# One visit per chunk for a linear attention's products on TensorE, and a reordered start

## The chip, the cores and the metric

One NeuronCore of a Trainium2 chip runs the whole kernel. The metric is the device time of one execution in microseconds. Engines are named as in the profile: PE is TensorE (PEld its weight loads), DVE is VectorE, ACT is ScalarE, POOL is GpSimd, SP is SyncE, which here only issues DMAs.

## What is computed

One transformer layer on x of 16 sequences of 512 tokens with 128 features, all in float32: a causal attention without softmax, in which q and k carry position angles, then a gate and two layer norms; then a mixture of experts (8 experts, top 2, with a capacity) beside a shared FFN, and a last layer norm. Cut to what matters:

```python
q = silu(x @ Wq); k = silu(x @ Wk); v = x @ Wv          # 16 heads of 8 features
q = concat([q * cos(ang), q * sin(ang)]); k = the same  # ang = theta[head] * position
energy = einsum('bhnd,bhmd->bhnm', q, k) * tril(ones)   # no softmax
out = einsum('bhnm,bhmd->bhnd', energy, v) @ Wo
out = out * sigmoid(x @ G1 @ G2)
x = layernorm(x + layernorm(out) * gamma + beta)
xn = x * rsqrt(mean(x * x)); top 2 of softmax(xn @ router_w.T), slots per expert up to the capacity
shared = (silu(x @ sg) * (x @ su)) @ sd                 # 128 -> 1024 -> 128
x = layernorm(x + shared + routed)
```

## The kernel before

The kernel is written engine by engine: each engine has its own program, whose order is fixed by hand, and semaphores order them against each other (`need(engine, semaphore, value)` waits for a value). Products that have to be exact to float32 are made of three faster ones (`three`: high times high, high times low, low times high), for which each operand is split into a high and a low part, on ACT and DVE for x, on DVE or POOL for weights.

**Three stages.** Stage 1 takes the sequences one after another, in steps b = -1 to 17: step b does the attention of sequence b, the projections of sequence b + 1 (`project`, and the transposes of x before it), the gate and first norm of sequence b - 1, and the routing of sequence b - 2. Steps 2 to 11 also do one shared FFN each: eight *pairs* (`shared_pair`, a gate product and an up product of 128x512, L1199 to L1201 in the profile), spread over the step, and the down projection (`shared_down`, L1314) at the beginning of the next step. ACT applies silu to the gate bank (L635), DVE multiplies with the up bank (`shared_hidden`, L889). There is one gate bank and one up bank, so that pair f + 1 waits for both. Steps 12 to 15 have no pairs. Stages 2 and 3 (experts, last sums) aren't touched.

**The attention of one sequence** is done in 4 chunks of 128 tokens, each in two halves (blocks of 64 tokens). Since there is no softmax, what lies more than a block back is carried by a state: k transposed times v, summed up block after block (`state`, PE, L1258, bank SBK), masked to the blocks of the diagonal of heads by DVE (L869, tile SM). Inside a block the energies are computed (`energies`, PE, L1239), masked causally on DVE (L863, tile EM, one instruction for each half of the heads), and multiplied with the values (in `attend`, L1282, on PE tiles of 64x32); the carried part is q times the masked state (L1277). The output of a chunk gathers in bank OB, and ACT copies it out (L615).

PE's `part(c, s)` is one *visit*: with s = 0 the energies of chunk c, the state of its first block, then carried part and attention of the first block of chunk c - 1; with s = 1 the state of the second block, then carried part and attention of the second block of chunk c - 1. Between the two visits of a chunk stand other products: after `part(0, 0)` half of the down projection and x's transposes, after `part(1, 0)` pair 0, after `part(2, 0)` pair 2, after `part(3, 0)` pair 5 and k's transposes. The state of block k has to wait until DVE has masked that of block k - 1 (it adds in the same bank). The second block's attention waits for the first one's (`pe_av0`). DVE's `mask(b, par, c, i)` masks the energies of half i of the heads, and the state of block 2c + i.

Queries are needed by head, with zeros between (tile QM); SP issues 16 DMAs from QT to QM per step (L355), and QM is cleared once at the beginning. VP, the values, has zeros in it too.

**The start.** DVE computes the table of sines and cosines from iota (POOL), theta (loaded) and one ACT instruction (Sin, L667); it also splits Wq, Wk and Wv. All loads of constants share one semaphore, `ld_w`. PE multiplies G1 by G2 (L1195). POOL makes masks and iotas, clears VP, QM and `empty` (L489 to L496), adds beta to x (`xb`, L520), splits the shared FFN's weights (L526, L528) in step 0 and writes `empty` to the experts' rows in HBM.

The lines which set the visits, in PE's program:

```python
need(pe, v_S, NS * b + k)                  # state: the one before is masked
need(pe, pe_av0, 4 * b + c + 1)            # attend, s = 1: the first block's is done
```

## Time and profile before

| | us |
|---|---|
| three runs: median (lowest to highest) | 1016.05 (1013.9 to 1021.47) |
| the profiled execution, its own time | 1007.74 |
| its span, first to last instruction | 1005.8 |
| PE busy in the span | 917.2 (91%) |
| DVE busy | 588.1 (58%) |
| ACT busy | 306.1 (30%) |
| POOL busy | 383.9 (38%) |
| mean granted clock of PE | 0.952 of 2.4 GHz |

Busy times overlap, so they don't add up to the span. A row of the timeline gives start and duration, engine and line, the instruction, output tile <- inputs with shapes, how many it stands for, and in brackets the idle time of the engine before it with what ended it. Matmuls are pipelined: their shown durations overlap, and what one costs PE is the distance from its start to the next one's. The start of an instruction on one engine can so be compared with that of another. A float32 product stands as two instructions in the trace.

### The profile page before, as it was taken

What the parts mean: (1) busy time and instruction counts of PE and PEld (TensorE: products, weight loads), DVE (VectorE), ACT (ScalarE), POOL (GpSimd) and SP (SyncE); (2) the same over time, 40 slices, a digit from 0 to 9 for tenths busy, and PEclk for the clock granted to TensorE, in tenths of its full rate; (3) what the DMA queues carried; (4) which work ended last, traced back from release to release, by engine and by line L of the source; (5) the groups of instructions that cost most, each with busy time, mean ns of one, the idle gap of its engine ahead of it and who ended that gap; (6) DMA issues with size and microseconds to landing.
All of it is one profiled execution on the core that took longest, in us unless ns stands there. A gap on an engine that the chain in (4) does not pass through costs nothing.

```text
span 1005.8 us, 25643 instructions
## 1 busy us (share of the span) xinstructions
PE 917.2 (91%) x10102; PEld 750.6 (75%) x10102; DVE 588.1 (58%) x1915; ACT 306.1 (30%) x664; POOL 383.9 (38%) x397
## 2 busy tenths in 40 slices
PE   0599999999999999999999999757999999999993
PEld 0476777778777787877778667646999999997883
DVE  7537667574765757566584667743333344338784
ACT  0222323232322313223231222011333343335453
POOL 9002040322404132240413443454355555537554
PEclk9879999999999999999999778768999999999997
DMA  3142420211202122120212222102233221127753
GB/s 105 23 153 63 141 81 20 68 36 52 73 24 77 23 66 47 41 75 24 69 23 69 69 58 51 41 12 77 71 99 104 101 90 61 51 63 228 231 190 105
DMA packets 89607, 76.79 MB, mean 76 GB/s; under 512 B 15572, under 2 KB 73227, under 8 KB 89489
## 3 DMA queue, kind: packets, MB, share of 16 engines
q1 hardware_dynamic: 81680, 59.24, 20.5%
q0 software_dynamic: 7808, 15.93, 4.6%
q8 instruction: 80, 1.31, 0.6%
q14 instruction: 39, 0.31, 0.1%
HBM read 32.93 MB, written 36.98 MB: 70 GB/s over the span
## 4 chain that ended last, share of the span: by engine, by line
PE 63%; DVE 22%; issue 6%; POOL 3%; DMA 2%; ACT 2%; SPq 1%; DVEq 0%; POOLq 0%; ACTq 0%
PE bank L1314 8%; PE bank L1486 7%; PE bank L1199 7%; PE bank L1201 5%; PE bank L1200 5%; PE bank L1258 5%; PE bank L1282 5%; PE energy_banks L1239 4%; PE energy_banks L1199 3%; DVE he L889 2%; PE energy_banks L1200 2%; PE energy_banks L1201 2%; PE bank L1531 2%; PE bank L1277 2%; DVE EM L863 2%
## 5 line engine op out<-in xcount | busy, mean ns | idle before, releaser
L542 POOL DMA_INDIRECT dispatched_rows<-x,slot x128 | 127.3, 995 | 58.8 <-issue 38.3
L1081 DVE TENSOR_TENSOR he<-sq,bank 128x512 f32<-128x512 f32 (+1 forms) x96 | 57.5, 599 | 111.3 <-PE bank L1201 75.2
L863 DVE TENSOR_TENSOR EM<-energy_banks,causal 128x512 f32<-128x512 f32 x128 | 87.6, 685 | 42.2 <-PE energy_banks L1239 42.2
L567 POOL DMA_INDIRECT expert_rows<-VP,goal_i x80 | 78.1, 977 | 88.6 <-DVE goal_i L1059 57.4
L515 POOL TENSOR_TENSOR rr<-vq,minus_half 128x8 f32<-128x8 f32 x16 | 26.2, 1637 | 213.6 <-DVE vq L1006 213.6
L889 DVE TENSOR_TENSOR he<-sf,bank 128x512 f32<-128x512 f32 x88 | 60.4, 686 | 78.8 <-PE bank L1201 61.0
L1199 PE MATMUL bank<-xgT_hi,ws_hi 128*128 128x512 f32 x216 | 97.2, 450 | 9.5 <-DVE he L889 7.5
L635 ACT ACTIVATE sf<-bank 128x512 f32<-128x512 f32 x88 | 52.7, 599 | 142.2 <-PE bank L1201 142.2
L1258 PEld LDWEIGHTS bank<-VP,Kt 64*128 64x128 f32 x448 | 61.9, 198 | 39.4 <-issue 37.3
L1314 PE MATMUL bank<-sd_s,he 128*128 128x128 f32 x704 | 84.2, 278 | 7.4 <-DVE he L889 7.4
L1314 PEld LDWEIGHTS bank<-sd_s,he 128*128 128x128 f32 x704 | 80.2, 192 | 10.4 <-DVE he L889 9.5
L1282 PE MATMUL bank<-EM,VP 64*32 64x64 f32 x4096 | 87.6, 226 | 0.0
L1200 PE MATMUL bank<-xgT_lo,ws_hi 128*128 128x512 f32 x216 | 86.5, 400 | 0.0
L1201 PE MATMUL bank<-xgT_hi,ws_lo 128*128 128x512 f32 x216 | 86.4, 400 | 0.0
L511 POOL TENSOR_TENSOR rs<-ve,minus_half 128x4 f32<-128x4 f32 x16 | 16.6, 1041 | 175.8 <-DVE ve L944 175.8
L1239 PE MATMUL energy_banks<-QM,KT 64*64 64x256 f32 x1024 | 75.1, 411 | 8.9 <-DVE EM L863 6.4
L1258 PE MATMUL bank<-VP,Kt 64*128 64x64 f32 x448 | 77.8, 297 | 0.9 <-DVE SM L869 0.9
L1486 PE MATMUL bank<-KT,he 128*128 128x128 f32 x640 | 74.0, 275 | 0.0
L733 ACT ACTIVATE sq<-energy_banks 128x512 f32<-128x512 f32 (+1 forms) x96 | 50.6, 527 | 75.7 <-PE energy_banks L1201 72.6
L1282 PEld LDWEIGHTS bank<-EM,VP 64*32 64x32 f32 x4096 | 66.2, 111 | 9.1
L1486 PEld LDWEIGHTS bank<-KT,he 128*128 128x128 f32 x640 | 72.8, 192 | 0.1
L1199 PE MATMUL bank<-xgT_hi,we_hi 128*128 128x512 f32 (+1 forms) x160 | 63.8, 399 | 7.9 <-DVE xgT_lo L836 7.4
(194 smaller groups left out, 1815.6 us busy)
## 6 DMA issues: line engine op xcount, KB each, us to landing
QM<-QT SPq DMA_DIRECT2D x256, 32.0 KB, 2.0
expert_rows<-zeros SPq DMA_DIRECT2D x16, 512.0 KB, 4.0
QM<-expert_rows SPq DMA_DIRECT2D x32, 256.0 KB, 3.5
QM<-x_rows SPq DMA_DIRECT2D x25, 256.0 KB, 3.0
dispatched_rows<-empty POOLq DMA_DIRECT2D x8, 650.0 KB
QM<-dispatched_rows SPq DMA_DIRECT2D x8, 650.0 KB
xin<-in_x SPq DMA_DIRECT2D x16, 256.0 KB
out_x<-QM SPq DMA_DIRECT2D x16, 256.0 KB, 2.5
```

The costliest lines, as they stand in the source:

```text
L542: g.indirect_dma_start(out=xg_d, out_offset=bass.IndirectOffsetOnAxis(ap=slot[:, par, j:j + 1], axis=0), in_=x1[:, par, j % NC, :], in_off ...
L567: g.indirect_dma_start(out=yd_d, out_offset=bass.IndirectOffsetOnAxis(ap=goal_i[:, par, t:t + 1], axis=0), in_=ye[:, par, t, :], in_offset ...
L863: v.tensor_tensor(EM[:, c % 2, i], EB2[:, i].rearrange("p (h n) -> p h n", h=8), causal[:].unsqueeze(1).broadcast_to([P, 8, T]), ALU.mult) ...
L889: v.tensor_tensor(hs[:, f], sf[:, f % 2], UB[:], ALU.mult).then_inc(v_h, 1)
L1199: t.matmul(dst, w_hi, x_hi, start=True, stop=False)
L1200: t.matmul(dst, w_hi, x_lo, start=False, stop=False)
L1201: return t.matmul(dst, w_lo, x_hi, start=False, stop=True)
L1239: ins = t.matmul(EB2[T * s:T * (s + 1), r, 256 * t2:256 * t2 + 256], KT[rows, par, t2, P * c + T * s:P * c + T * (s + 1)], QM[rows, par, c ...
L1258: ins = t.matmul(SBK[:, T * half:T * half + T], Kt[tok, par, c, P * half:P * half + P], v_rows(par, c, half, tok), start=(k == 0 and half ...
L1282: ins = t.matmul(OB[32 * j:32 * j + 32, tok], VP[keys, par, c, 32 * h:32 * h + 32], EM[keys, c % 2, h % 8 // 4, h // 8 * 4 + h % 4], start ...
L1314: ins = t.matmul(UB[:, P * c:P * (c + 1)], hs[:, f, P * c:P * (c + 1)], sd_s[:, f], start=(f == 0), stop=(f == 7))
L1486: ins = t.matmul((OB, SBK)[hp][:, P * c:P * (c + 1)], he[:, hp, f, P * c:P * (c + 1)], wd[:, par, f], start=(f == 0), stop=(f == 3))
```

## The change

On PE, `part(c, s)` becomes `part(c)`: the two visits are one, in the order energies, state of the first block, carried parts of both blocks of the chunk before, attention of both, state of the second block. `attend` is split in two functions, `carried` and `attend`, with other start flags. What stood between the visits now stands behind. On DVE, `mask(b, par, c)` masks both halves of the energies and then the first block's state; the second block's is masked by `prefix(b, 2c + 1)`, which stands where the second mask stood, and in chunk 3 there is none. At the start: loads are in another order, with semaphores of their own for Wq and Wk (`ld_q`), theta (`ld_t`), and G1, G2, Wv (`ld_g`); PE transposes x first and multiplies G1 by G2 behind that, into the other bank; the cast of `before` comes at the end of DVE's chain; ACT clears the first half of VP and all of QM with copies of zeros; POOL makes the iota and `bits` first, and clears the second half of VP and `empty` only after the sine (`c_sin`); and POOL's split of the shared weights moves from step 0 to step 1.

```diff
-            for dst, src in [(sq[:, 0], wqk), (sq[:, 1, 0:D], wvg), (g1t_s, g1t), (g2_s, g2), (wo_s[:], wo),
...
+            sp.dma_start(sq[:, 0], wqk).then_inc(ld_q, 16)
+            sp.dma_start(theta_s[:], theta).then_inc(ld_t, 16)
+            for dst, src in [(g1t_s, g1t), (g2_s, g2), (sq[:, 1, 0:D], wvg)]:
+                sp.dma_start(dst, src).then_inc(ld_g, 16)
+            for dst, src in [(bet[:], beta.rearrange("(o d) -> o d", o=1).broadcast_to([P, D])), (wo_s[:], wo), (rwt_s[:], rwt),
...
                     if b == -1:
-                        sp.wait_ge(c_pool, 22)
+                        sp.wait_ge(z_qm, 2)
...
-            g.memset(VP[:, 0], 0.0).then_inc(c_pool, 1)
-            g.memset(VP[:, 1], 0.0).then_inc(c_pool, 1)
-            g.memset(QM[:, 0], 0.0).then_inc(c_pool, 1)
-            g.memset(QM[:, 1], 0.0).then_inc(c_pool, 1)
...
+            gp.wait_ge(c_sin, 1)
+            g.memset(VP[:, 1], 0.0).then_inc(c_pool, 1)
+            g.memset(empty[:], 0.0).then_inc(c_pool, 1)
...
-                if b == 0:
+                if b == 1:
 
                     gp.wait_ge(s_ld, 48)
...
+            def clear(t, count):
+
+                return a.activation(t.rearrange("p (a n) -> p a n", n=P), zeros[:].unsqueeze(1).broadcast_to([P, count // P, P]), ACT.Copy)
+            clear(VP[:, 0].rearrange("p c n -> p (c n)"), 4 * 512).then_inc(z_vp, 1)
...
-            dve.wait_ge(c_pool, 18)
+            dve.wait_ge(c_pool, 5)
             link(v.tensor_reduce(cosine[:], bits[:], AX.X, ALU.add))
-            link(v.tensor_copy(before[:], before_f))
...
-            def mask(b, par, c, i):
+            def mask(b, par, c):
 
                 if within(b, 0, B - 1):
...
+                    for i in (0, 1):
+                        need(dve, pe_E, 8 * b + 2 * c + i + 1)
+                        need(dve, pe_av, 4 * b + c - 1)
+                        v.tensor_tensor(EM[:, c % 2, i], EB2[:, i].rearrange("p (h n) -> p h n", h=8),
+                                        causal[:].unsqueeze(1).broadcast_to([P, 8, T]), ALU.mult).then_inc(v_mask, 1)
+                    prefix(b, 2 * c)
+
+            def prefix(b, k):
+
+                if within(b, 0, B - 1) and k < NS:
+                    need(dve, pe_S, NS * b + k + 1)
+                    need(dve, pe_av, 4 * (b - 1) + (k + 1) // 2 + 1)
+                    v.tensor_tensor(SM[:, k], SBK[:, 0:128], headmask[:].rearrange("p t n -> p (t n)"),
+                                    ALU.mult).then_inc(v_S, 1)
...
-                mask(b, par, 1, 0)
+                mask(b, par, 1)
                 shared_hidden(b, 0)
-                mask(b, par, 1, 1)
+                prefix(b, 3)
                 shared_hidden(b, 1)
...
-                def attend(b, par, c, s):
+                def carried(b, par, c, s):
 
                     if s == 0:
                         need(pe, a_out, 4 * b + c)
-                        need(pe, v_S, NS * b + 2 * c)
+                    k = 2 * c + s
+                    need(pe, v_S, NS * b + k)
...
-                def part(c, s):
+                def part(c):
 
                     if core:
-                        if s == 0:
-                            energies(c)
-                        state(c, s)
-                    if c > 0 and core:
-                        attend(b, par, c - 1, s)
-                    elif c == 0 and back:
-                        attend(b - 1, 1 - par, 3, s)
+                        energies(c)
+                        state(c, 0)
+                    if (c > 0 and core) or (c == 0 and back):
+                        of = (b, par, c - 1) if c > 0 else (b - 1, 1 - par, 3)
+                        for do in (carried, attend):
+                            for s in (0, 1):
+                                do(*of, s)
+                    if core:
+                        state(c, 1)
...
-                part(0, 0)
+                part(0)
                 shared_down((0, 1))
...
-                part(0, 1)
                 shared_down((2, 3))
...
-                part(1, 0)
+                part(1)
                 shared_pair(0)
-                part(1, 1)
                 shared_pair(1)
```

**What stands where.** PE, step 4, from the first block's attention of chunk 2's first visit to behind its second visit, before the change (L1199 to L1201 are a pair's products, L1258 the state, L1277 carried parts, L1282 attention):

```order
L1282 MATMUL bank<-EM,VP 32x64 x16
L1199 MATMUL bank<-xgT_hi,ws_hi 128x512
L1200 MATMUL bank<-xgT_lo,ws_hi 128x512
L1201 MATMUL bank<-xgT_hi,ws_lo 128x512
L1199 MATMUL bank<-xgT_hi,ws_hi 128x512
L1200 MATMUL bank<-xgT_lo,ws_hi 128x512
L1201 MATMUL bank<-xgT_hi,ws_lo 128x512
L1258 MATMUL bank<-VP,Kt 128x64 x2
L1277 MATMUL bank<-QT,SM 64x64 x2
L1282 MATMUL bank<-EM,VP 32x64 x16
L1199 MATMUL bank<-xgT_hi,ws_hi 128x512
L1200 MATMUL bank<-xgT_lo,ws_hi 128x512
```

And PE at the same place after the change (there L1249 are energies, L1268 the state, L1282 carried parts, L1297 attention, L1210 to L1212 a pair):

```order
L1249 MATMUL energy_banks<-QM,KT 64x256 x8
L1268 MATMUL bank<-VP,Kt 128x64 x2
L1282 MATMUL bank<-QT,SM 64x64 x4
L1297 MATMUL bank<-EM,VP 32x64 x32
L1268 MATMUL bank<-VP,Kt 128x64 x2
L1210 MATMUL bank<-xgT_hi,ws_hi 128x512
L1211 MATMUL bank<-xgT_lo,ws_hi 128x512
L1212 MATMUL bank<-xgT_hi,ws_lo 128x512
L1210 MATMUL bank<-xgT_hi,ws_hi 128x512
L1211 MATMUL bank<-xgT_lo,ws_hi 128x512
L1212 MATMUL bank<-xgT_hi,ws_lo 128x512
L1210 MATMUL bank<-xgT_hi,ws_hi 128x512
```

The state of the second block stands last in the visit, both carried parts and both attentions are together, and pair 2 is followed by pair 3 at once.

DVE, from the scaling of x1 at the end of a step to the split of x at the beginning of the next, before (L889 is the hidden tile of pair 7, L863 masks energies, L869 a state):

```order
L906 TENSOR_SCALAR x<-s,mv,rr 128x128 x4
L908 TENSOR_SCALAR x<-x 128x4
L889 TENSOR_TENSOR he<-sf,bank 128x512
L863 TENSOR_TENSOR EM<-energy_banks,causal 128x512
L869 TENSOR_TENSOR SM<-bank,headmask 128x128
L920 TENSOR_TENSOR xgT_lo<-bank,xgT_hi 128x512
L863 TENSOR_TENSOR EM<-energy_banks,causal 128x512
L869 TENSOR_TENSOR SM<-bank,headmask 128x128
```

And DVE after the change (L908 is the hidden tile, L879 masks energies, L888 a state):

```order
L925 TENSOR_SCALAR x<-s,mv,rr 128x128 x4
L927 TENSOR_SCALAR x<-x 128x4
L908 TENSOR_TENSOR he<-sf,bank 128x512
L879 TENSOR_TENSOR EM<-energy_banks,causal 128x512 x2
L888 TENSOR_TENSOR SM<-bank,headmask 128x128
L939 TENSOR_TENSOR xgT_lo<-bank,xgT_hi 128x512
L888 TENSOR_TENSOR SM<-bank,headmask 128x128
```

Both halves' energies and the first state now stand ahead of x's split, the second state behind it.

POOL, from the clear of VP to the split in step 1, after the change (L500 and L501 are the clears behind the sine, L527 and L529 the split of the shared weights):

```order
L500 MEMSET VP 128x2048
L501 MEMSET empty 128x1300
L503 MEMSET empty 128x10
L521 TENSOR_TENSOR xb<-xin,bet 128x512 x2
L535 DMA dispatched_rows<-empty 128x1300 x4
L512 TENSOR_TENSOR rs<-ve,minus_half 128x4
L516 TENSOR_TENSOR rr<-vq,minus_half 128x8
L521 TENSOR_TENSOR xb<-xin,bet 128x512
L527 CAST ws_hi<-he 128x1024
L529 TENSOR_TENSOR ws_lo<-he,ws_hi 128x1024
L527 CAST ws_hi<-he 128x1024
L529 TENSOR_TENSOR ws_lo<-he,ws_hi 128x1024
```

Before the change the four instructions of the split stood behind the two of `xb`, ahead of the first `dispatched_rows`, and QM's clears between VP's and that of `empty`.

## Rows read from the trace of the kernel before

**Rows 1.** Busy time by stage: stretch and length, PE, PEld, DVE, ACT, POOL, PEclk, DMA.

```profile
0.00:45.20 45.20, 11.57 (x39) 8.61 (x39) 32.41 (x24) 8.14 (x16) 25.97 (x39) 0.96 0.22 65
133.80:547.00 413.20, 406.50 (x5240) 325.30 (x5239) 258.27 (x886) 116.35 (x258) 116.39 (x108) 1.00 0.19 52
```

**Rows 2.** Timeline and one stretch's DVE time: the start.

```profile
5.55 11.38 DVE L819 CAST before<-wv 128x128 bf16<-128x128 f32 x1
18.77 1.63 DVE L825 TENSOR_TENSOR we_lo<-sq,we_hi 128x512 fp32r<-128x512 f32 x1
...
27.65:35.85 8.20, 7.88 (x10) 1.00 0.00 0
...
35.84 1.06 ACT L667 ACTIVATE table<-table 128x1024 f32<-128x1024 f32 x1 [2.98 <-DVE table L842]
37.02 1.29 DVE L856 TENSOR_TENSOR QT<-sq,table 128x512 f32<-128x512 f32 x2 [1.22 <-ACT table L667]
45.20 1.67 PE L1239 MATMUL energy_banks<-QM,KT 64*64 64x256 f32 x16 [2.43 <-DMA QM<-QT]
```

**Rows 3.** Timeline of PE, a step with pairs: chunk 1's second visit.

```profile
281.90 0.40 PE L1201 MATMUL bank<-xgT_hi,ws_lo 128*128 128x512 f32 x1
282.23 0.66 PE L1258 MATMUL bank<-VP,Kt 64*128 64x64 f32 x4
282.81 0.34 PE L1277 MATMUL bank<-QT,SM 128*64 128x64 f32 x4
283.08 0.65 PE L1282 MATMUL bank<-EM,VP 64*32 64x64 f32 x32
283.66 0.51 PE L1199 MATMUL bank<-xgT_hi,ws_hi 128*128 128x512 f32 x1
284.00 0.40 PE L1200 MATMUL bank<-xgT_lo,ws_hi 128*128 128x512 f32 x1
284.24 0.39 PE L1201 MATMUL bank<-xgT_hi,ws_lo 128*128 128x512 f32 x1
```

**Rows 4.** Timeline of PE, step 15: the two attentions of a chunk, nothing between.

```profile
639.54 0.65 PE L1282 MATMUL bank<-EM,VP 64*32 64x64 f32 x32
640.37 0.34 PE L1277 MATMUL bank<-QT,SM 128*64 128x64 f32 x4 [0.18 <-PE bank L1282]
```

**Rows 5.** Timeline of PE: from pair 6's end to pair 7's up product.

```profile
306.14 0.40 PE L1201 MATMUL bank<-xgT_hi,ws_lo 128*128 128x512 f32 x1
306.54 0.51 PE L1199 MATMUL bank<-xgT_hi,ws_hi 128*128 128x512 f32 x1
...
307.39 0.50 PE L1199 MATMUL bank<-xgT_hi,ws_hi 128*128 128x512 f32 x1
```

**Rows 6.** Timelines of PE and DVE: chunk 0 of a step with pairs.

```profile
267.90 3.84 PE L1314 MATMUL bank<-sd_s,he 128*128 128x128 f32 x32 [0.66 <-DVE he L889]
268.37 0.28 DVE L869 TENSOR_TENSOR SM<-bank,headmask 128x128 f32<-128x128 f32 x1
```

**Rows 7.** Timeline of DVE: hidden tiles 5 and 6 of a step with pairs.

```profile
303.22 0.69 DVE L889 TENSOR_TENSOR he<-sf,bank 128x512 f32<-128x512 f32 x1
306.64 0.69 DVE L889 TENSOR_TENSOR he<-sf,bank 128x512 f32<-128x512 f32 x1
```

**Rows 8.** Timeline of steps 1 and 2, and POOL's time in one stretch of the start.

```profile
75.17 0.66 PE L1346 MATMUL bank<-ident,xin 128*128 128x128 f32 x4
77.33 0.47 PE L1199 MATMUL bank<-xgT_hi,we_hi 128*128 128x512 f32 x1
98.03 2.05 DVE L906 TENSOR_SCALAR x<-s,mv,rr 128x128 f32<-128x128 f32 x4 [1.16 <-POOL rr L515]
...
19.80:27.40 7.60, 7.41 (x5) 1.00 0.00 0
```

**Rows 9.** Timeline of PE: the energies at the beginning of step 14.

```profile
590.34 1.09 PE L1239 MATMUL energy_banks<-QM,KT 64*64 64x256 f32 x16 [1.77 <-DVE EM L863]
```

More of the change, by code:

```diff
@@ L842, in _ @@
             link(v.tensor_scalar(table[:], table[:], -PI_IN, None, ALU.max))
+            dve.wait_ge(c_pool, 21)
+            link(v.tensor_copy(before[:], before_f))
             def turn(f, fp, i):
@@ L1192, in _ @@
             t = nc.tensor
-            pe.wait_ge(ld_w, 9 * 16)
-            t.matmul(PB[0][:, 0:D], g1t_s, g2_s, start=True, stop=True).then_inc(c_g, 1)
             pe.wait_ge(c_id, 2)
```

122 lines of the change are left out of this document (60 added, 62 removed).

## The prediction

> **What bounds the kernel now.** I read the table of busy time by stage first, then the timeline of each place in which the change acts. In the first 45.20 us TensorE works for 11.57 us: everything waits for a chain of constants. From 133.80 to 547.00 us TensorE is busy for 406.50 of 413.20 us at a granted clock of 1.00 (2.4 GHz): whatever costs TensorE's time there costs the kernel's [rows 1]. That is most of the ten steps (b = 2 to 11) that carry the shared FFN's eight pairs. The four steps after them carry none and leave TensorE some room; what follows isn't touched.
>
> **The beginning.** VectorE's cast of `before` is its second instruction and lasted 11.38 us, while GpSimd cleared VP, QM and `empty`. The argument of the sine was ready at 35.8, the sine ran at 35.84, Q was turned from 37.02 on, and the first energies came at 45.20 [rows 2]. In the changed kernel ScalarE clears QM and half of VP, the cast stands at the chain's end, and Wq with Wk, and theta, have load semaphores of their own.
>
> I work out the new chain from VectorE's own rows. The first two loads should land near 5 us, and GpSimd's short constants end near 6.2 (both estimates, from the order of issue). So the high part of Wq, Wk ends near 6.3, its low part near 7.0, that of x near 7.7. What is left is one link after another: three small ones 0.9, two tables 0.8, then what took from 27.65 to 35.85 before, 8.2 us with 0.7 for x's low part in it, so 7.5 [rows 2], and the cast 0.2. That is 9.4 us, to 17.1. The sine takes 1.07 with its start, to 18.3. Two turns (1.29) take it to 19.7. From their end at 38.31 to 45.20 the copies took 6.9: energies at 26.6. ScalarE's clears are hidden: by the sine's 1.06 us for 1024 columns each half of QM costs at most 4.2 us, and both end near 16, before the sine. Were they late by 5 us, so would be the copies.
>
> One thing isn't in the trace: the end of the sine now releases GpSimd's clears of VP's other half and of `empty` at the same moment as VectorE's turns, products of two SBUF operands. Those 3,348 columns take about 2.9 us, by the 13,588 that went with the cast's 11.38. A product of that kind beside GpSimd's arithmetic took 1.63 us instead of some 0.7 [rows 2]. The bounds are 0 and 2.9 us of waiting; I take the middle, 1.5. Energies then start at 28.1: **-17 us**, bounds -20 and -12 (the last with the loads late too).
>
> The Trainium skill (SBUF — State Buffer, "Who interferes with whom") says that a VectorE instruction with two SBUF inputs contends with a GpSimd instruction that reads SBUF, not with one that only writes it. By that the two clears hold back no turn, and this term is -18.5. The row of 1.63 us agrees for the reading case; no row here shows the writing one.
>
> **The steps with pairs: what the join removes and adds.** A chunk's second visit took TensorE from 282.23 to 283.66, 1.43 us: state 0.58, carried part 0.27, attention 0.58. It began 0.33 after the pair's last product, where such products follow each other by 0.23 (entry 0.10); the next pair's second product came 0.34 after its first (exit 0.11). So 1.64 us go [rows 3]. In their place come 0.24 (carried part, without a change of shape), 0.58 (second attention), 0.58 (state, now last), and a wait: the second attention needs the first one finished. That wait stands once in the trace where the second visit follows the first at once: 639.54 to 640.37 is 0.83 for 0.58 of work, so 0.25 [rows 4]. Sum 1.65: the join by itself gains nothing, since the old order hid that wait under a pair.
>
> The pair that stood between the visits now touches the next one. Pairs 6 and 7 do that before: the gate product starts 0.40 after the last up product instead of 0.23, its second comes 0.11 late as after any stop, and the up product starts at 307.39 instead of 307.34, with a stop's 0.10 again [rows 5]: 0.17 + 0.11 + 0.05 + 0.10 = 0.43 us. ScalarE has to read the gate bank and VectorE the up bank, and only a visit covered that. Chunks 1 and 2: 2 x 0.43 = **+0.86 us a step**.
>
> Chunk 0. Before, VectorE finishes the last hidden tile, masks one half, then at 268.37 its state; TensorE, which had stood 0.66 us for the hidden tile, goes into the down projection at 267.90 [rows 6]. Now the second state stands ahead of the down projection, and needs the other half masked (0.60, the mask's start to start) and then the first state (0.28): 268.37 + 0.60 + 0.28 = 269.25, with 0.58 of state 269.9. That is 2.0 late, and the 1.43 + 0.10 of the old visit go: **+0.47**. Behind the wait stand, on TensorE, the down projection and x's transposes.
>
> Chunk 3 has no last state. TensorE gets to pair 5 later by 0.24 + 0.25 + 0.58 = 1.07, and saves 0.85 afterwards. VectorE's hidden tile 5 (303.22) follows TensorE and becomes 304.3. From it to hidden tile 6 VectorE took 3.4 us, 0.6 of it the mask that is gone: 307.1 for 306.64, and pair 7 waits for that tile [rows 7]. I take **+0.42**.
>
> A step: 0.86 + 0.47 + 0.42 = 1.75; ten: **+17.5 us**. Bounds: +8 (the wait half hidden, VectorE catching up in chunks 0 and 3) and +26 (both half as dear again).
>
> The Trainium skill (TensorEngine Tiling (Array Packing), "Key Properties") says that a change of tiling mode drains TensorE. The joined visit makes three changes fewer a chunk, which speaks for it; but the rows hold that price already, 0.10 and 0.11 at the rims and 0.03 inside.
>
> **The steps without pairs.** In steps 0, 1 and the first part of 2, x's transposes now stand behind both halves of the visit, and the split of x on ScalarE and VectorE, which the second half covered, is bare. At step 1 transposes at 75.17 led to a projection at 77.33, just when x's low part was there [rows 8]; behind the joined visit the transposes are at 76.9 and 2.1 us more make nearly 78.8: +1.4. At step 0, where the second state waits for both masks, it is +1.6; the joins' own waits add 0.6. In step 2 VectorE scales x1 (98.03) ahead of the masks, so the second state waits until 102.2, and the projection is 2.2 late. Sum **+5.8**.
>
> GpSimd's split of the shared weights (7.6 us in four instructions [rows 8]) moves from the beginning to step 1, behind the moments. There it meets VectorE's scaling, which already took 2.05 us beside one GpSimd instruction, and ends near 107.5, about when step 2's pair 0, which needs it, comes. Behind a held scaling stand both masks and the second state. Bounds 0 and 7; I take **+2.5**, since few of VectorE's instructions there have both operands in SBUF.
>
> Steps 12 to 15: TensorE stood 1.77 us before the energies, for a mask that VectorE made after the moments [rows 9]. That goes; but the next step's masks still come after the routing, and the second state waits for them. Chunks 1 and 2 pay 0.2 each, the rest wins about 0.2: **+1**, bounds -2 and +4.
>
> **Sum.** -17 + 17.5 + 5.8 + 2.5 + 1 = +9.8 us on the profiled 1007.74 (its span 1005.8): 1017.5. The median of the runs is 1016.05, 0.8% above that execution; I add the same difference to it: **1026 us**.
>
> **The rivals.**
> - *The join is nearly free, so the kernel is faster.* The end of the first attention is hidden by the loads of the second, and VectorE catches up in chunks 0 and 3. Then a step costs the two touching pairs, 0.86, less 0.35 for the shapes: 0.5, ten steps 5. With -19 at the start, +4 in steps 0 to 2 and -1 later it is -11, 1005 us. For it: VectorE is idle for 37% of those steps [rows 1]. Against it: the 0.25 of [rows 4], and the 0.66 that TensorE already stands at the place that matters [rows 6]. It decides below 0.8 us a step. Chance 0.11.
> - *The beginning gives only 10.* Casts and scalings, the kind held for 11.38 us, meet GpSimd's short constants, the clears hold both turns, and ScalarE's second clear is late: energies at 35. Then +16.8, 1033 us. For it: the cast [rows 2]; against it: GpSimd has nothing to do from 6 us to the sine. Chance 0.15.
> - *The moved split of the weights costs its upper bound*, by holding the scaling and pair 0: +7 for +2.5: 1030.5 us. For it: 2.05 us for the scaling [rows 8]; against it: the split is over before the step's later masks. Chance 0.14.
> - The forecast: 0.60.
>
> **How the numbers follow.** A measurement of this kernel tells about 1% (10 us) from no change, and the forecast stands at that edge. Of its 0.60 I give 0.22 to slower by over 1% and 0.38 to within; of the second and third 0.23 to slower and 0.06 to within; the first is at -1.1%, so faster by over 1%. Slower 0.45, same 0.44, faster 0.11. The range goes from -5 us to +20: 1011 to 1036.
>
> **What would show it.** The first energies at 26 to 30 us; the cast of `before` under 0.5 us; between the same rows of two steps with pairs 1.4 to 2.1 us more than before; in front of chunk 0's second state a wait for VectorE's state mask; 0.25 us between the two attentions; a gap before the gate product of pairs 1 and 3. The forecast is wrong if such a step grows by less than 0.8 us, or if the energies start after 34.

## The result and the profile after

The changed kernel takes **1042.1 us** (median of 10 runs, 1031.3 to 1054.7), the kernel before on the same chip 1015.8 (10 runs): ratio 1.028, 95% interval 1.022 to 1.034. It is slower by 2.8%, where 1% was forecast, and lies outside the range (1011 to 1036). The profiled execution took 1042.35 us, its span is 1040.4, 34.6 more than that of the one before. The medians differ by 26.3 only: the profiled execution of the kernel before was 8 us under its median, so some 8 of the 34.6 us belong to that execution and not to the change. (All ratios leave disturbed executions out, so a ratio can differ from the quotient of two medians.)

Busy time by stage of the kernel after: stretch and length, then PE, PEld, DVE, ACT, POOL, each with its number of instructions, then PEclk, DMA share, GB/s.

```profile
0.00:140.00 140.00, 112.19 (x1412) 83.23 (x1413) 74.22 (x196) 41.56 (x80) 36.01 (x57) 0.83 0.33 99
140.00:540.00 400.00, 386.19 (x4791) 306.54 (x4790) 239.80 (x820) 106.96 (x246) 96.49 (x91) 0.97 0.17 46
540.00:640.00 100.00, 90.40 (x1295) 71.31 (x1293) 59.38 (x235) 21.09 (x56) 35.31 (x33) 0.85 0.21 53
640.00:740.00 100.00, 76.79 (x766) 59.07 (x765) 51.28 (x248) 14.52 (x35) 44.31 (x44) 0.66 0.19 55
```

The same stretches, without that of the steps with pairs, in the kernel before:

```profile
0.00:140.00 140.00, 102.78 (x1365) 76.29 (x1366) 88.39 (x195) 33.85 (x77) 41.45 (x56) 0.93 0.31 94
540.00:640.00 100.00, 93.92 (x1564) 71.51 (x1556) 68.21 (x294) 21.84 (x60) 36.34 (x34) 0.86 0.20 51
640.00:740.00 100.00, 78.17 (x527) 65.19 (x516) 46.73 (x179) 24.66 (x48) 48.75 (x49) 0.81 0.20 63
```

The column to read is PEclk, the mean granted clock of TensorE as a share of 2.4 GHz. In the steps with pairs it was 1.00 [rows 1] and is 0.97; from 640 to 740 us it was 0.81 and is 0.66. The forecast has no term for it.

**The beginning** went a little better than forecast. Timeline of DVE, POOL and PE:

```profile
16.08 0.23 DVE L857 CAST before<-wv 128x128 bf16<-128x128 f32 x1
17.27 1.29 DVE L871 TENSOR_TENSOR QT<-sq,table 128x512 f32<-128x512 f32 x2 [0.96 <-ACT table L678]
17.19 1.80 POOL L500 MEMSET VP<- 128x2048 f32 x1 [10.98 <-ACT table L678]
18.93 1.19 POOL L501 MEMSET empty<- 128x1300 f32 x1
```

The cast takes 0.23 us for 11.38 [rows 2], the two turns of Q their 1.29 although GpSimd clears VP beside them, and the first energies come at 25.40 for 45.20: -19.8 (forecast -17).

**A step with pairs.** The energies open each chunk's visit. Timeline of PE, chunks 0 to 3 of step 5 and chunk 0 of step 6, first of the kernel before, then of the one after:

```profile
221.20 1.09 PE L1239 MATMUL energy_banks<-QM,KT 64*64 64x256 f32 x16
234.92 1.09 PE L1239 MATMUL energy_banks<-QM,KT 64*64 64x256 f32 x16
244.21 1.09 PE L1239 MATMUL energy_banks<-QM,KT 64*64 64x256 f32 x16
255.44 1.09 PE L1239 MATMUL energy_banks<-QM,KT 64*64 64x256 f32 x16
264.72 1.09 PE L1239 MATMUL energy_banks<-QM,KT 64*64 64x256 f32 x16
```

```profile
223.29 1.09 PE L1249 MATMUL energy_banks<-QM,KT 64*64 64x256 f32 x16
237.31 1.09 PE L1249 MATMUL energy_banks<-QM,KT 64*64 64x256 f32 x16
246.99 1.09 PE L1249 MATMUL energy_banks<-QM,KT 64*64 64x256 f32 x16
258.50 1.09 PE L1249 MATMUL energy_banks<-QM,KT 64*64 64x256 f32 x16
268.01 1.09 PE L1249 MATMUL energy_banks<-QM,KT 64*64 64x256 f32 x16
```

The differences are 13.72, 9.29, 11.23, 9.28 before and 14.02, 9.68, 11.51, 9.51 after: chunk 0 costs 0.30 more, then 0.39, 0.28, 0.23, in all 1.2 us. But step 4, just ahead, took 47.5 (175.83 to 223.29). There the rows of chunk 0's visit, from its second attention on, and the same state one step later read:

```profile
178.68 0.65 PE L1297 MATMUL bank<-EM,VP 64*32 64x64 f32 x32 [0.20 <-PE bank L1297]
180.34 0.66 PE L1268 MATMUL bank<-VP,Kt 64*128 64x64 f32 x4 [1.02 <-DVE SM L888]
180.93 5.47 PE L1330 MATMUL bank<-sd_s,he 128*128 128x128 f32 x32
...
227.81 0.66 PE L1268 MATMUL bank<-VP,Kt 64*128 64x64 f32 x4 [1.03 <-DVE SM L888]
```

and the stretches of 2 us over those of step 4:

```profile
180.00:182.00 2.00, 1.66 (x13) 1.59 (x14) 0.29 (x2) 0.00 (x0) 1.39 (x3) 1.00 0.74 204
182.00:184.00 2.00, 2.00 (x12) 2.00 (x12) 0.00 (x0) 0.00 (x0) 1.70 (x2) 0.51 1.05 277
184.00:186.00 2.00, 2.00 (x13) 2.00 (x13) 0.00 (x0) 0.00 (x0) 1.39 (x3) 0.64 0.20 71
```

TensorE waits 1.02 us for VectorE's state mask, right behind its thin products (carried parts and attention, on tiles of 128x64 and 64x32 of the array); then the granted clock falls to its lower level, 1.2 GHz, for 3.4 us, and the first half of the down projection takes 5.47 us for 3.84 [rows 6]. It falls once more behind chunk 1's visit, at 195.7, where TensorE has not waited. This repeats in every second step. The steps between have the same visits and the same wait (1.03 us at 227.81) without any fall, so the wait alone doesn't bring one.

Over steps 3 to 11, from the energies of chunk 1 of step 3 to those of step 12, before and then after,

```profile
147.57 0.66 PE L1239 MATMUL energy_banks<-QM,KT 64*64 64x256 f32 x8
539.71 0.86 PE L1239 MATMUL energy_banks<-QM,KT 64*64 64x256 f32 x10
145.17 0.88 PE L1249 MATMUL energy_banks<-QM,KT 64*64 64x256 f32 x12
560.20 0.88 PE L1249 MATMUL energy_banks<-QM,KT 64*64 64x256 f32 x12
```

the kernel after is 22.9 us longer: nine times 1.15 (a step's growth where the clock stays at 1.00) make 10.4 us, and 12.5 are clock. The trace has nine falls there, 30.7 us at 1.2 GHz, and none before.

The Trainium skill (TensorE: Matmul & The Clock Gate, "Terms") puts the price of low time at half its length when the clock is halved. By that it would be 15.4 us, an estimate from that page. These rows give less, 12.5.

Where the time went, from the profiled executions, after minus before:

| stretch | forecast | profiles |
|---|---|---|
| up to the first energies | -17 | -19.8 |
| from there to chunk 1 of step 2 | +8.3 | +14.1 |
| from there to chunk 1 of step 12 | +17.5 | +26.2 |
| from there to the end | +1 | +14.1 |
| sum | +9.8 | +34.6 |

The third line hardly changes between executions: steps 3 to 11 took 392.0 to 392.2 us in all six profiles of kernels with two visits, and 415.0 and 415.1 in those of the changed kernel and of the join alone. The second and the fourth also change from one execution to another: the run `e11_cast_late` below changes only one cast at the beginning, and its profile (of an execution of 1022.3 us) has 4.8 and 11.6 us more in them than the one before.

### The profile page after: what moved, and what is told of

Same layout as the page of the kernel before. It is cut to its first block, busy times and chain, and to the rows that moved or that the text cites. A ratio compares the mean times of both kernels' runs of the same rounds, so it can differ in the third digit from the quotient of the medians.

```text
span 1040.4 us, 25584 instructions
## 1 busy us (share of the span) xinstructions
PE 946.8 (91%) x10102; PEld 772.5 (74%) x10102; DVE 574.5 (55%) x1915; ACT 309.1 (30%) x667; POOL 372.7 (36%) x394
## 3 DMA queue, kind: packets, MB, share of 16 engines
q1 hardware_dynamic: 81680, 59.24, 19.8%
## 4 chain that ended last, share of the span: by engine, by line
PE 70%; DVE 17%; issue 6%; POOL 2%; DMA 2%; ACT 1%; SPq 1%; DVEq 0%; POOLq 0%; ACTq 0%
PE bank L1210 8%; PE bank L1330 8%; PE bank L1507 7%; PE bank L1212 7%; PE bank L1211 7%; PE bank L1268 6%; PE bank L1297 5%; PE energy_banks L1249 5%; PE energy_banks L1210 2%; PE energy_banks L1211 2%; PE energy_banks L1212 2%; DVE EM L879 2%; PE bank L1552 2%; DVE he L908 2%; PE bank L1393 2%
## 5 line engine op out<-in xcount | busy, mean ns | idle before, releaser
L1210 PE MATMUL bank<-xgT_hi,ws_hi 128*128 128x512 f32 x216 | 100.7, 466 | 13.2 <-DVE he L908 9.4
L908 DVE TENSOR_TENSOR he<-sf,bank 128x512 f32<-128x512 f32 x88 | 60.2, 684 | 91.5 <-PE bank L1212 60.9
L516 POOL TENSOR_TENSOR rr<-vq,minus_half 128x8 f32<-128x8 f32 x16 | 26.2, 1637 | 231.2 <-DVE vq L1021 231.2
L879 DVE TENSOR_TENSOR EM<-energy_banks,causal 128x512 f32<-128x512 f32 x128 | 82.2, 683 | 43.0 <-PE energy_banks L1249 43.0
L1268 PEld LDWEIGHTS bank<-VP,Kt 64*128 64x128 f32 x448 | 65.0, 207 | 55.0 <-issue 28.1
L1268 PE MATMUL bank<-VP,Kt 64*128 64x64 f32 x448 | 81.3, 307 | 21.4 <-DVE SM L888 21.4
L1297 PE MATMUL bank<-EM,VP 64*32 64x64 f32 x4096 | 89.3, 229 | 6.8 <-PE bank L1297 2.1
L1330 PE MATMUL bank<-sd_s,he 128*128 128x128 f32 x704 | 92.5, 296 | 0.8 <-DVE he L908 0.8
L1330 PEld LDWEIGHTS bank<-sd_s,he 128*128 128x128 f32 x704 | 89.6, 210 | 2.0 <-DVE he L908 1.3
L1212 PE MATMUL bank<-xgT_hi,ws_lo 128*128 128x512 f32 x216 | 89.5, 414 | 0.0
L1211 PE MATMUL bank<-xgT_lo,ws_hi 128*128 128x512 f32 x216 | 89.2, 413 | 0.0
L1297 PEld LDWEIGHTS bank<-EM,VP 64*32 64x32 f32 x4096 | 67.6, 113 | 22.3 <-PE bank L1297 17.7
L1249 PE MATMUL energy_banks<-QM,KT 64*64 64x256 f32 x1024 | 77.6, 423 | 2.4 <-DMA QM<-QT 2.2
L1210 PEld LDWEIGHTS bank<-xgT_hi,ws_hi 128*128 128x128 f32 x216 | 42.7, 198 | 48.5 <-DVE he L908 22.8
```

What stands on the lines that cost most here:

```text
L879: v.tensor_tensor(EM[:, c % 2, i], EB2[:, i].rearrange("p (h n) -> p h n", h=8), causal[:].unsqueeze(1).broadcast_to([P, 8, T]), ALU.mult) ...
L908: v.tensor_tensor(hs[:, f], sf[:, f % 2], UB[:], ALU.mult).then_inc(v_h, 1)
L1210: t.matmul(dst, w_hi, x_hi, start=True, stop=False)
L1211: t.matmul(dst, w_hi, x_lo, start=False, stop=False)
L1212: return t.matmul(dst, w_lo, x_hi, start=False, stop=True)
L1249: ins = t.matmul(EB2[T * s:T * (s + 1), r, 256 * t2:256 * t2 + 256], KT[rows, par, t2, P * c + T * s:P * c + T * (s + 1)], QM[rows, par, c ...
```

## The experiments

**What each half of the change does**, with four chunks in two visits or in one (short name "joined"). In these kernels, `JOIN` names the chunks whose two visits are one; a sketch of the edits:

```
# new start only: the changed kernel with
+JOIN = ()                 # part(c, 0) and part(c, 1), with the other products between
# split back, besides:
-if b == 1:                # POOL's split of the shared weights
+if b == 0:
# join only: the kernel before (its loads, constants and split) with
+JOIN = (0, 1, 2, 3)       # part(c, 0) does all, in the order of the changed kernel
```

New start, two visits, split in step 1:

> The new order of loads and constants with the split of the shared weights in step 1, and the visits as before the change (two a chunk, the pairs between). Theory A (the joined visit costs the time, two thirds of it by stretches of granted clock near 0.5 that begin with its wait for VectorE's state mask; the beginning gains near 20 us): energies of step 0 at 25 to 26 us, steps 3 to 12 at 43.5 to 43.6 us each with the granted clock at 1.00 from 150 to 540 us, and 1000 to 1008 us against some 1016 of the kernel before. Rival B (what costs is the moved start: GpSimd's split in step 1 and the low clock of step 0): the steps with pairs still cost 43.55, but the gain of the start is given back by the energies of step 3, and the time is 1012 to 1020 us. Rival C (the changed start shifts the clock's pattern in the steps with pairs too): low stretches there without any joined visit, over 1020 us.

Join only:

> The old order of loads and constants, and the joined visits. Theory A: energies of step 0 at 45.2 us, each step with pairs 44.7 us where the clock stays at 1.00 and 47.5 where it falls, some 46 on the mean (+23 us over steps 3 to 11), steps 12 to 17 longer by another 10 to 14, and 1045 to 1060 us. Rival B (the joined visit costs only its mechanics, 1.2 to 1.8 us a step, and the moved start has set off the clock): 44.7 in every step, clock at 1.00, 1025 to 1035 us.

New start, two visits, split in step 0:

> As the first, with GpSimd's split of the shared weights back in step 0. Theory A: the scaling of x1 in step 1 (5.67 us in the changed kernel) is back near 2 us, energies of step 3 4 to 7 us earlier than in the first, 995 to 1003 us. Rival B (the split costs nothing where it stands, the low clock of steps 0 to 2 takes the time): same as the first within 2 us. Rival C (back in step 0 the split holds VectorE or ScalarE beside the new chain, and the energies of step 0 or the projection of step 1 are later): slower than the first by 2 us or more.

Measured: 1000.0 us (ratio 0.988, 0.984 to 0.991), **1061.0** (1.049, 1.045 to 1.052) and **994.8** (0.982, 0.979 to 0.986). Stretch 140 to 540 us of the first and of the second:

```profile
140.00:540.00 400.00, 394.01 (x5066) 314.93 (x5067) 253.40 (x873) 114.68 (x257) 108.80 (x100) 1.00 0.19 49
```

```profile
140.00:540.00 400.00, 384.73 (x4797) 305.18 (x4796) 239.68 (x833) 105.90 (x245) 104.85 (x98) 0.97 0.18 49
```

Theory A held in the main three times. The second lies 1 us above its span; the third lies 0.2 below its own, and its energies of step 3 come 10.8 us earlier than the first's, not 4 to 7, of which the end keeps only a part. The join alone brings the low clock, with the old start as with the new: nine falls in steps 3 to 11 in both. The start is worth 1.2%, and 1.8% with the split left in step 0: the moved split costs 0.5%, 5.3 us. The scaling of x1 in step 1 shows where; timeline of DVE and POOL of the first kernel:

```profile
79.24 5.66 DVE L924 TENSOR_SCALAR x<-s,mv,rr 128x128 f32<-128x128 f32 x4 [1.16 <-POOL rr L517]
79.17 1.27 POOL L522 TENSOR_TENSOR xb<-xin,bet 128x512 f32<-128x512 f32 x1
80.38 1.03 POOL L528 CAST ws_hi<-he 128x1024 fp32r<-128x1024 f32 x1
```

It takes 5.66 us; with the split in step 0 it is 2.04.

**Is it the wait?** Four products are put into chunk 0's wait, or behind it, in steps 3 to 12:

```
 if core:
+    if c == 0 and within(b, 3, FIRST_LATE + 2):
+        need(pe, s_w, 4)
+        for n in range(4):
+            t.matmul(PB[1][:], ws_hi[:, 0, 0:P], ws_hi[:, 0, 0:512], start=True, stop=True)
     state(c, 1)          # second kernel: the same lines below this one
```

> The changed kernel, with four products of 128x512 of the shared weights, into a bank that is free there, on TensorE ahead of chunk 0's last state in steps 3 to 13, in place of about 1.0 us of waiting for VectorE's state mask. They add work that nobody needs (4 x 0.23 us). Theory A (the fall of the clock follows this wait and the thin products around it): no stretch near 0.5 in steps 3 to 12, 44.7 to 44.9 us each, and some 12 to 15 us less than the changed kernel: 1026 to 1032 us. Rival B (the wait itself and what is queued behind it are the loss, the clock is a consequence of nothing on TensorE): steps as in the changed kernel or longer by up to 0.3 us, 1040 to 1046 us. Rival C (the whole of the joined visit, with the long run of products on half or a quarter of the array, lowers the clock, not the wait): low stretches stay in every second step, and the time is 1040 us or more.

> The changed kernel with the same four products of 128x512 in steps 3 to 13, but behind chunk 0's last state: they add the same work to the same place of the step, and the wait before that state stays as it is. Theory A (the wait itself, as a stretch in which TensorE stands): the low stretches stay, a step costs the 0.95 us of the products more, 46.5 to 47.5 us, and 1050 us or more. Rival B (what counts is how much TensorE does over the whole visit and what follows): no low stretch, a step 45.6 to 45.8, 1035 to 1042 us.

Measured: in the wait 1029.0 us (1.017, 1.013 to 1.020), 1.1% less than the changed kernel by the ratios; behind it 1049.0 (1.032, 1.027 to 1.038). Chunk 0 of a step, PE, filler in the wait:

```profile
176.15 0.65 PE L1304 MATMUL bank<-EM,VP 64*32 64x64 f32 x32 [0.20 <-PE bank L1304]
176.73 1.21 PE L1364 MATMUL bank<-ws_hi 128*128 128x512 f32 x4
177.88 0.66 PE L1273 MATMUL bank<-VP,Kt 64*128 64x64 f32 x4
```

The filler costs nothing: steps 3 to 11 take 44.7 us each, but one of 45.9 with the only low stretch. With the same work behind the wait they take 47.2 twice and 45.6 once in three steps, and PEclk is 0.97; six falls are left of nine. So it isn't the amount of work in the step: at this place it matters much whether TensorE stands. The next experiment shows that this isn't all. (The first profile is of one of that kernel's faster executions, but the changed kernel with all fillers, below, shows the same in one near its median.) The total behind the wait came out 1 us under what Theory A gave (1050 or more).

**Taking the wait away**, by VectorE's order:

```
 mask(b, par, 0):
-  two masks of the energies, then the state's mask
+  the state's mask, then the two masks of the energies
```

> The changed kernel, with VectorE's first state mask of a step ahead of the two masks of chunk 0's energies, so that TensorE's last state of chunk 0 finds it done: the wait of about 1.0 us is taken away with nothing put into it. Theory A (the fall of the granted clock goes with this wait): the wait before that state under 0.1 us, no stretch near 0.5 in steps 3 to 11, a step 43.7 to 44.0 us (44.73 with the wait filled, less about 0.9), and 1015 to 1024 us. Rival B (the joined visit as a whole lowers the clock; the four filler products only gave it more to count): low stretches stay in every second step, steps 45 us on the mean, 1030 us or more. Rival C (VectorE now waits for the first state and its later instructions are late): steps over 44.3 us with the clock at 1.00.

Measured: 1015.6 us, ratio 1.001 (0.998 to 1.005). The place in step 5:

```profile
221.02 0.65 PE L1308 MATMUL bank<-EM,VP 64*32 64x64 f32 x32 [0.20 <-PE bank L1308]
...
221.16 0.28 DVE L891 TENSOR_TENSOR SM<-bank,headmask 128x128 f32<-128x128 f32 x1
221.36 1.27 DVE L884 TENSOR_TENSOR EM<-energy_banks,causal 128x512 f32<-128x512 f32 x2
...
221.60 0.66 PE L1277 MATMUL bank<-VP,Kt 64*128 64x64 f32 x4
```

At a clock of 1.00 a step takes 43.60 us, as long as before the change (43.55): the 1.0 us of wait and the 0.66 before the down projection [rows 6] have paid for the touching pairs. This one order of two masks is worth 2.7%. But Theory A is only half right: in two steps of three one low stretch stays, behind the visit of chunk 1 or 2, where no such wait stands. Six falls are left in steps 3 to 11, and the kernel is still 1.4% over the one with the new start and two visits (0.988).

**Which chunks.** `JOIN = (0,)` and `JOIN = (1, 2, 3)`, the other chunks in two visits, masks in the order of the changed kernel:

> Only chunk 0 in one visit, chunks 1 to 3 in two; new beginning, split of the shared weights in step 1, as in the kernel of the new start alone (1000.0 us). Theory A (chunk 0's wait is what lowers the clock): low stretches in every second step or so; mechanics +0.3 to +0.6 us a step, with the clock 1.5 to 2 us a step, 1018 to 1030 us. Rival B (it takes all four joined visits to lower the clock): clock at 1.00 in steps 3 to 11, steps 43.9 to 44.2, 1003 to 1010 us.

> Chunks 1 to 3 in one visit, chunk 0 in two as before; new beginning, split in step 1. Theory A: no wait for the state mask, clock at 1.00 in steps 3 to 11; a step 44.2 to 44.5 us, since the touching pairs of chunks 1 and 2 (0.43 each by the prediction) and chunk 3's lateness stay; 1008 to 1015 us. Rival B (the joined visits of the other chunks lower the clock): low stretches, 1020 us or more. The two rows with chunk 0 alone and with chunks 1 to 3 should add up to the whole joined visit, 1.15 us a step at a clock of 1.00.

Measured: chunk 0 alone 1035.1 us (1.017, 1.011 to 1.022), the other three 1007.3 (0.994, 0.991 to 0.998; 0.7 us below Theory A's span). At a clock of 1.00 their steps take 43.91 and 44.33: +0.36 and +0.78, together 1.14. The sum of the parts holds. But chunk 0 alone had low stretches in eight of the ten steps from 3 to 12, up to 6.8 us long, and lies over what Theory A gave; the other three had none in steps 3 to 11. Its own wait, 1.05 us, is that of the whole join.

**The best of both?** Chunk 0 joined with the state's mask first, chunks 1 to 3 in two visits, split in step 0:

> Chunk 0 alone in one visit, with VectorE's first state mask ahead of the masks; chunks 1 to 3 in two visits; new beginning, split of the shared weights in step 0. Theory A (measured so far, at a clock of 1.00: a step 43.55 with two visits, +0.36 for chunk 0 and +0.78 for chunks 1 to 3 joined, and 43.60 with all joined and the mask first, so the mask's order is worth 1.1): 43.60 - 0.78 = 42.8 us a step, ten steps 7 less than the kernel of new start and split in step 0 (994.8): 986 to 990 us with the clock at 1.00, up to 998 if it falls in some steps as it did with all joined. Rival B (the mask's order is worth something only when all chunks are joined): 43.5 or more a step, 995 us or more.

Measured: 1018.3 us, the median of seven executions in two groups, three of 998 to 1003 us and four of 1018 to 1023. The ratio, 0.987 (0.983 to 0.992), is that of the three alone. Neither group is under the two-visit kernel's 994.8, so this isn't the best of both. Stretches of the profiled one:

```profile
130.00:258.00 128.00, 127.32 (x1646) 102.03 (x1645) 82.82 (x285) 37.15 (x84) 35.16 (x34) 1.00 0.19 51
258.00:520.00 262.00, 260.61 (x3263) 210.01 (x3262) 165.78 (x570) 74.47 (x168) 68.56 (x64) 0.96 0.18 47
```

Steps 3 to 5 take 42.8 us each, the number of Theory A; the next six take 44.4, with one low stretch each, though nothing in the program differs. The total is where Rival B had it.

**Visit, or the time at which it comes?** With all chunks joined and the mask first, three products more in a full run of pairs:

```
 need(pe, a_sf, n)
+for dummy in range(3 if f == 4 and within(b, 3, FIRST_LATE + 2) else 0):
+    t.matmul(GB[:], ws_hi[:, 0, 0:P], ws_hi[:, 0, 0:512], start=True, stop=True)
 three(GB[:], ...)
```

> All chunks joined with the first state mask ahead (43.60 us a step at a clock of 1.00, one stretch of 3.4 us near 0.5 in two of three steps, behind the visits of chunk 1 or 2), and three products of 128x512 more inside the run of pairs, ahead of pair 4 in steps 3 to 12, where TensorE doesn't wait: no visit changes, each step is 0.68 us longer, 44.28. That is the length of a step of the kernel with chunks 1 to 3 joined, whose steps showed no low stretch. Theory P (whether a joined visit is followed by a fall hangs on how the visits fall in time, not on the visit alone): the number of low stretches in steps 3 to 11 changes, to 0 to 2 or to 8 and more, from 6. Theory V (the visit itself brings the fall): 5 to 7 stretches again, steps 44.3 and 45.4, and 7 us more than the 1015.6.

Measured: 1016.4 us, ratio 1.009 (1.005 to 1.013). One low stretch in step 3, none in the eight steps from 4 to 11, which take 44.30 to 44.34 each. That is Theory P: no visit was touched, and the falls are gone; up to chunk 1 of step 12 the two profiles are within 1 us (541.95 and 542.90) though the second has nine times three products more in between, some 6.1 us. The total speaks for Theory V, 0.8% more. The two go together only if the number of falls differs between executions. It seems to: the first profile was of an execution of 1024.9 us with a mean granted clock of 0.909, while others of that kernel had up to 0.930 at 1010.4 us (median 1015.6). The second was of one at its median (1016.3, clock 0.929). So a visit of thin products makes a fall possible, and whether it comes changes from step to step and from execution to execution. That the time at which the visits come decides it is the likeliest reading, from two profiles, and no more than that.

Low stretches in steps 3 to 11, one profile each, in pieces of 3.4 us: none with two visits everywhere and none with chunks 1 to 3 joined; one with the filler in the wait, one with the three products more; six with the filler behind the wait, six with the mask first, six in the best of both; nine in the changed kernel and in the join alone; eleven with chunk 0 alone joined. Every kernel with falls there has chunk 0 joined.

**Filler in the other waits.** Two visits, split in step 0, and

```
+if c == 0 and within(b, FIRST_LATE + 3, FIRST_LATE + 5):   # steps 13 to 15
+    need(pe, a_kt, 2 * b + 2)
+    for n in range(7): t.matmul(PB[1][:], ws_hi[:, 0, 0:P], ws_hi[:, 0, 0:512], start=True, stop=True)
 energies(c)
```

> New beginning, two visits, split of the shared weights in step 0, and seven products of 128x512 of the shared weights on TensorE in front of chunk 0's energies in steps 13 to 15, where it otherwise waits 1.77 us for VectorE's mask. Theory A (in the steps without pairs too the low clock follows such waits): the low stretches of 549 to 640 us, 68 us in all with the new start and split in step 0, shrink by half or more, and the time is 5 to 15 us less than the 994.8: 980 to 990 us. Rival B (these steps are thin all through, so that a few products change nothing): 993 to 997 us, low stretches as before.

The same with filler in the beginning:

```
+for n in range(16 if f == 0 else 0): t.matmul(EB2[:, 0], wqk_hi[:, 0:P], wqk_hi, start=True, stop=True)
 for i in (0, 1):                    # values of tile f
...
+if b == 0 and c == 0:
+    for n in range(8): t.matmul(EB2[:, 0], wqk_hi[:, 0:P], wqk_hi, start=True, stop=True)
 energies(c)
```

> The kernel of new start, two visits, split of the shared weights in step 0 and filler products in steps 13 to 15 (984.0 us), with filler in the beginning too: 16 products of 128x512 before the values of tile 0 (TensorE waits 6.2 us there) and 8 in front of the first energies (2.3 us). Theory A (here too the low clock follows a wait): the 24 us at 1.2 GHz of 26 to 50 us go or halve, step 0 takes 22 to 25 us for 29 (energies of chunk 1 to the next step's), and the time is 975 to 981 us. Rival B (the clock of the beginning is low whatever is put into the gaps): 982 to 987 us, or more if the filler is late itself.

And all of these fillers, with the four of chunk 0's wait, in the changed kernel:

> The changed kernel as it is (all chunks joined, split in step 1), with filler products in its waits: four ahead of chunk 0's last state in steps 3 to 12, seven ahead of the energies of steps 13 to 15, and those of the beginning. What is left against the kernel before is the work and the waits of the change at a clock held up. Theory A: steps 3 to 11 44.7 us each with no low stretch, steps 12 to 15 without the long ones, 1010 to 1022 us: the granted clock then made 20 to 30 of the changed kernel's 1042. Rival B (in steps 12 to 15 and 0 to 2 it is the waits that cost, not the clock): 1027 us or more, as with the filler in steps 3 to 12 alone (1029).

Measured: 984.0 us (0.973, 0.970 to 0.976), **978.4** with the beginning filled too (0.973, 0.968 to 0.978), and 1023.8 for the changed kernel with all three fillers (1.014, 1.006 to 1.022). Stretch 540 to 640 us without and with filler in steps 13 to 15:

```profile
540.00:640.00 100.00, 91.89 (x1314) 71.41 (x1313) 63.21 (x284) 17.58 (x48) 38.41 (x37) 0.69 0.20 50
```

```profile
540.00:640.00 100.00, 83.49 (x1415) 64.01 (x1409) 73.26 (x346) 19.15 (x52) 47.72 (x45) 0.90 0.21 53
```

And the beginning of the second, PE:

```profile
12.04 3.83 PE L1437 MATMUL energy_banks<-we_hi 128*128 128x512 f32 x16
18.68 0.58 PE L1487 MATMUL bank<-we_hi,xgT_hi 128*128 128x256 f32 x1 [2.81 <-ACT sq L619]
...
22.89 2.09 PE L1350 MATMUL energy_banks<-we_hi 128*128 128x512 f32 x8
25.40 0.88 PE L1254 MATMUL energy_banks<-QM,KT 64*64 64x256 f32 x12 [0.42 <-DMA QM<-QT]
```

In steps 13 to 15, products that nobody needs win about 10 us: 994.8 to 984.0 us, 0.982 to 0.973 with intervals that don't touch, as Theory A had it. What those of the beginning do isn't shown. The energies still come at 25.40, and step 0 takes 22.7 us for 29.2 in the profile without them; but the kernel with the split in step 0 and no filler at all, whose program is the same there, took 22.4 us (31.50 to 53.88). Step 0 so changes by itself from execution to execution. The median is 5.6 us lower, and the two ratios are the same.

In the changed kernel the fillers hold the clock in steps 3 to 11 (one low stretch), but not in step 2 (20.5 us low) and in steps 13 and 15 (10.2 and 37.5): 1023.8 lies between what the two theories gave. What it is there stays open.

**GpSimd's clears and the cast.** The kernel before, only this moved:

```
-link(v.tensor_copy(before[:], before_f))      # second instruction
 ...
 link(v.tensor_scalar(table[:], table[:], -PI_IN, None, ALU.max))
+link(v.tensor_copy(before[:], before_f))
```

> The kernel before, with nothing changed but the place of VectorE's cast of `before`: behind the last operation on the table, where the changed kernel has it. Theory A (GpSimd's clears of VP, QM and empty hold the first cast or scaling of VectorE that comes, whichever it is, until 16.9 us): another instruction takes the 11 us in its place, the energies of step 0 come at 44 to 45.2 us, no measurable difference. Rival B (it is that one cast that is held): VectorE's chain is 11 us earlier, the energies come at 34 to 36 us, and the time is 5 to 10 us less.

Measured: 0.996 (0.990 to 1.002). Timeline of DVE:

```profile
9.24 7.88 DVE L823 CAST we_hi<-sq 128x512 fp32r<-128x512 f32 x1 [3.35 <-DMA bet<-in_beta]
17.16 0.69 DVE L824 TENSOR_TENSOR we_lo<-sq,we_hi 128x512 fp32r<-128x512 f32 x1
...
34.45 0.23 DVE L842 CAST before<-wv 128x128 bf16<-128x128 f32 x1
```

The next large cast is held in its place, until 17.12, where GpSimd's clears end; the energies come at 43.84. Two scalings of 128x1 at 5.55 and 5.74 passed. The Trainium skill (SBUF — State Buffer, "Who interferes with whom") has a VectorE cast in a mode with two ports wait for the whole GpSimd instruction that came first. These rows agree that it waits, and show more: the cast waits through four clears in a row, which start at 8.76, 12.21, 15.66 and 16.90, not only through the one under way. Moving the cast alone gives nothing; the changed kernel gains because the clears themselves stand elsewhere.

## Why the prediction was wrong

- **The clock: the step that failed.** "TensorE is busy for 406.50 of 413.20 us at a granted clock of 1.00 (2.4 GHz): whatever costs TensorE's time there costs the kernel's." The second half is right; but I took the 1.00 for a condition that the change leaves as it is, and the sum has no term for it. The change moved waits and thin products together, and in their place the profiles show 30.7 us at 1.2 GHz, which cost 12.5 us in steps 3 to 11. The filler in the wait shows it: more work, 1.1% less time. That joined visits, chunk 0's above all, bring falls is shown; what decides in which step one comes stays open.
- **Start**: -17 forecast, first energies at 28.1; they came at 25.4, near the bound of -20. The clears don't hold the turns (they took 3.0 us for the 2.9 that I had put; my own division gives 2.8). The rule of the Trainium skill (SBUF — State Buffer, "Who interferes with whom"), by which a clear that only writes holds no product of two operands, gave -18.5, and the turns agree with it. The rest, 1.3, is mostly a chain that was quicker than I had worked out: the turns of Q ended at 18.56 for 19.7.
- **A step**: 1.75 forecast at a clock of 1.00, 1.15 measured. Chunks 1 and 2 forecast +0.43 each, measured +0.39 and +0.28; chunk 0 +0.47, measured +0.30 to +0.36; chunk 3 +0.42, measured +0.23. In chunk 3 hidden tile 5 comes 0.85 later after the energies and hidden tile 6 only 0.23: VectorE caught up on the mask that it no longer does. The sum for the join itself was 0.2 too dear in chunk 2: both carried parts take 0.39 us there for 0.27 and 0.24, and the wait between the attentions is 0.15 for 0.25 (0.27 in chunk 0). So every term had its sign and was too large. With the clock a step took 2.5, over the forecast.
- **Steps 0 to 2**: +5.8 and +2.5 for the split; from the first energies to chunk 1 of step 2 it was 14.1 (58.12 to 72.22). With two visits the split alone made 5.5 us of it (from chunk 1 of step 1 to that of step 2: 31.7 us with it, 26.2 without), and 5.3 by the ratios: of 0 to 7 I had taken 2.5. "Few of VectorE's instructions there have both operands in SBUF" overlooked that the scaling is held too (5.66 us for 2.04), which reads one full tile, `s` (`mv` and `rr` are one number a partition). The rest isn't the visits alone: from 25 to 52 us the granted clock was 0.50, and it was 0.50 for 24 us from 26 us on in a profile with two visits too. One term was also added up wrongly: 76.9 and 2.1 us make 79.0, which gives +1.7 for step 1 and not +1.4.
- **Steps 12 to 15**: +1, bounds -2 and +4; +14.1 from step 12 on. How much of that is the change isn't shown. The same stretch, from chunk 1 of step 12 to the end, took 466 us in the kernel before, 478 in it with only the cast moved, 466 and 476 in those with the new start and two visits, and 469 to 484 in those with chunk 0 joined. The fillers of steps 13 to 15 bring it to 458 with two visits.
- **Rivals**: "the join is nearly free" fell in the changed kernel. Its condition (VectorE in time for chunk 0) is what the state's mask ahead of the others sets up, and then a step takes 43.60 at a clock of 1.00, as before the change; but with the falls that kernel is 1.4% over two visits with the same start. "The beginning gives only 10" fell; by the ratios the start with the moved split gives 12.6, and 17.9 without. "The moved split at its upper bound" was nearer than my value.
- The chances: 0.45 for slower was the largest, and slower it was; the range was too low. Neither sign that I named for "wrong" (a step under 0.8, energies after 34) came, though two of the signs for "right" failed: the energies came before 26, and from step 4 on the steps grew by 1.2 or by 3.7 to 4.0 us (chunk 0 to chunk 0), not by 1.4 to 2.1. The list had no sign for the clock.

## What to carry to other kernels

Read the granted clock as a resource that the present order of work pays for. Each low stretch of 3.4 us behind joined thin products cost 1.1 to 1.6 us, more than the wait of 1 us itself, and even useless products of full size in that wait won time; so look at the granted clock before moving waits and small products together. When two engines alternate on short work, their order on the slower one can decide the whole: the state's mask first took 2.7% off the changed kernel. Of this change keep the start, with GpSimd's split where it was.

## What I had not expected

- The same program can hold 1.00 for three steps and then fall in each of six (42.8 and 44.4 us a step). So a difference of 1% between two orders of this kernel need not lie in the orders.
- Useless work in three waits of 1.77 us takes the kernel with the new start, two visits and the split in step 0 from 0.982 to 0.973 of the time before.
- A cast that waits for GpSimd's clears is charged with the whole wait in its own duration (11.38 or 7.88 us for 0.23 and about 0.7 of work), so no view of waits shows it.
